# A relation pass whose gates are multiplied on ScalarE and whose sums are added two groups later

## What was changed

In the relation pass:

- `one_hot` compares all 8 tiles in one instruction (128 x 1536), without the gates.
- A new function `weigh` on ScalarE multiplies each of the 8 tiles of `hot`, in place, by the edges' gates. TensorE waits for it (`weighed`) instead of the compare, and VectorE waits for the weighing of two groups back before it overwrites `gate`.
- VectorE's list becomes `[(one_hot, 0), (add, 2)]`: the compare of group n stands before the additions of group n - 2.
- `add_up` and `add` go by halves: TensorE counts `summed` after 4 tiles and after 8, and VectorE counts `added` after each two windows. A half of `add_up(n)` waits only for its own half of `added`.
- The four register loads of a group stand together ahead of its additions.

In the MLP pass:

- The lift moves from VectorE to ScalarE, behind a drain in `outer_normalise`.
- The gates' bias is added by TensorE, one more product for each tile. `gate_logits` falls away.
- `bend` and `gates` become one ScalarE piece, two steps after the transposition. The table is stored one step earlier.

```diff
@@ rel_pass
             def gather(n):
-                wait(pool, s.summed, n - RING + 1)
+                wait(pool, s.summed, 2 * (n - RING + 1))
...
             def one_hot(n):
                 dve.wait_ge(s.gathered[n % RING], landed(sh, n))
+                wait(dve, s.weighed, n - 1)
                 gated(types[:, n, :], n % RING)
                 nc.vector.tensor_reduce(gate[:, n % 2, :], mask[:, :, :], AX.X, ALU.add)
                 dve.drain()
-                wait(dve, s.summed, n - HALF + 1)
-                for t in range(T):
-                    end = nc.vector.tensor_scalar(hot[:, n % HALF, t, :], p_keys[:, :], key[:, n, t:t + 1], gate[:, n % 2, t:t + 1], ALU.is_equal, ALU.mult)
-                end.then_inc(s.onehot, 1)
+                wait(dve, s.summed, 2 * (n - HALF + 1))
+                nc.vector.tensor_tensor(hot[:, n % HALF, :, :], tiled(key[:, n, :], T, KEYS), over_tiles(p_keys[:, :], T, KEYS), ALU.is_equal).then_inc(s.onehot, 1)

             def add(n):
-                dve.wait_ge(s.summed, n + 1)
+                at = [dve.value_load(ring_i[0:1, v:v + 1], min_val=0, max_val=MARGIN - R) for v in range(n * PAIRS, (n + 1) * PAIRS)]
                 for w in range(PAIRS):
-                    v = n * PAIRS + w
-                    first = dve.value_load(ring_i[0:1, v:v + 1], min_val=0, max_val=MARGIN - R)
-                    part = net.ring[:, bass.ds(first, KEYS)]
+                    if w % 2 == 0:
+                        dve.wait_ge(s.summed, 2 * n + w // 2 + 1)
+                    part = net.ring[:, bass.ds(at[w], KEYS)]
                     nc.vector.tensor_tensor(part, part, p_sum[w // 2][:, w % 2, 0:KEYS], ALU.add)
                     end = dve.drain()
-                end.then_inc(s.added, 1)
+                    if w % 2:
+                        end.then_inc(s.added, 1)
...
-                drive(sh, [(add, 1), (one_hot, 0)], pieces(True))
+                drive(sh, [(one_hot, 0), (add, 2)], pieces(True))
...
+            def weigh(n):
+                act.wait_ge(s.onehot, n + 1)
+                for t in range(T):
+                    slot = hot[:, n % HALF, t, :]
+                    end = nc.scalar.activation(slot, slot, ACT.Copy, scale=gate[:, n % 2, t:t + 1])
+                end.then_inc(s.weighed, 1)
...
-                drive(sh, [], pieces)
+                drive(sh, [(weigh, 0)], pieces)
...
             def add_up(n):
-                pe.wait_ge(s.onehot, n + 1)
-                wait(pe, s.added, n)
-                for t in range(T):
...
+                pe.wait_ge(s.weighed, n + 1)
+                for half in range(2):
+                    if n:
+                        pe.wait_ge(s.added, 2 * (n - 1) + half + 1)
+                    for t in range(half * T // 2, (half + 1) * T // 2):
...
+                    end.then_inc(s.summed, 1)
@@ mlp_pass
-            def lift(unit):
...
-            def gate_logits(unit):
...
-            def gates(unit):
...
             def outer_normalise(unit):
...
+                act.drain()
+                wait(act, s.stored[k], 16 * (unit.u // 2))
+                nc.scalar.activation(stage[:, k, 0:unit.tiles, 0:F], net.x[:, tiles_of(unit), :], ACT.Identity, bias=one_col[:, 0:1]).then_inc(s.lifted, 1)
...
-            def bend(unit):
...
+            def gates(unit):
+                act.wait_ge(s.gate_product, unit.u + 1)
+                nc.scalar.activation(curve[:, 0:unit.tiles, :], p_gate(unit)[:, 0:unit.tiles, :], ACT.Tanh, scale=0.5).then_inc(s.gate_read, 1)
+                act.drain()
+                nc.scalar.activation(stage[:, unit.u % 2, 0:unit.tiles, F:GATED], curve[:, 0:unit.tiles, :], ACT.Identity, scale=0.5, bias=half_col[:, 0:1]).then_inc(s.tab_done, 1)
...
             def gate_product(unit):
...
-                    end = nc.tensor.matmul(p_gate(unit)[:, i, :], new_of(unit)[:, i, :], net.rel_gate[:, :], start=True, stop=True)
+                    nc.tensor.matmul(p_gate(unit)[:, i, :], new_of(unit)[:, i, :], net.rel_gate[:, :], start=True, stop=False)
+                    end = nc.tensor.matmul(p_gate(unit)[:, i, :], net.ones_row[:, :], gate_b[:, :], start=False, stop=True)
```

More of the change, by code:

```diff
@@ L1543, in add_up @@
             def add_up(n):
[L1545 to L1551 removed]
+                pe.wait_ge(s.weighed, n + 1)
[3 more added lines that the diff above has]
+                    for t in range(half * T // 2, (half + 1) * T // 2):
+                        w, lead_in = divmod(t, T // PAIRS)
+                        end = nc.tensor.matmul(p_sum[half][:, w % 2, 0:KEYS], rows[:, n % RING, t, 0:F], hot[:, n % HALF, t, :],
+                                               start=(lead_in == 0), stop=(lead_in == T // PAIRS - 1))
+                    end.then_inc(s.summed, 1)
             def turn_x(unit):
@@ L1659, in mlp_pass @@
         pu = s.ps("pu", [P, UNIT, P])
-        logit = s.sb("logit", [P, UNIT, R])
+        gate_b = s.sb("gate_b", [1, R])
+        half_col = s.sb("half_col", [P, 1])
+        one_col = s.sb("one_col", [P, 1])
         curve = s.sb("curve", [P, UNIT, R])
@@ L1905, in outer_factors @@
                 dve.drain().then_inc(s.outer_factored, 1)
-            def lift(unit):
-                m, k = unit.tiles, unit.u % 2
-                dve.wait_ge(s.normed, unit.u + 1)
-                wait(dve, s.stored[k], 16 * (unit.u // 2))
-                nc.vector.tensor_scalar(stage[:, k, 0:m, 0:F], net.x[:, tiles_of(unit), :], 1.0, None, ALU.add).then_inc(s.lifted, 1)
-            def gate_logits(unit):
-                m = unit.tiles
-                dve.wait_ge(s.gate_product, unit.u + 1)
-                nc.vector.tensor_tensor(logit[:, 0:m, :], p_gate(unit)[:, 0:m, :], over_tiles(net.rel_gate_bias[:, :], m, R), ALU.add).then_inc(s.gate_logits, 1)
-            def gates(unit):
-                m = unit.tiles
-                dve.wait_ge(s.curved, unit.u + 1)
-                nc.vector.tensor_scalar(stage[:, unit.u % 2, 0:m, F:GATED], curve[:, 0:m, :], 0.5, 0.5, ALU.mult, ALU.add)
-                dve.drain().then_inc(s.tab_done, 1)
             steps = [(copy_w2t, WEIGHTS_FIRST + 2), (lambda unit: lift_weights(unit, 0), WEIGHTS_FIRST + 4), (lambda unit: lift_weights(unit, 1), WEIGHTS_FIRST + 5),
-                     (fold_gates, WEIGHTS_FIRST + 6), (join, 6), (inner_factors, 8), (node_affine, 9), (residual, 11), (outer_factors, 13),
-                     (lift, NORMED_AT), (gate_logits, OfTable(2)), (gates, OfTable(4))]
+                     (fold_gates, WEIGHTS_FIRST + 6), (join, 6), (inner_factors, 8), (node_affine, 9), (residual, 11), (outer_factors, 13)]
             nc.vector.memset(minus[:, :], -1.0)
+            nc.vector.memset(one_col[:, :], 1.0)
+            nc.vector.memset(half_col[:, :], 0.5)
             nc.vector.memset(eps[:, :], EPS)
@@ L2006, in outer_normalise @@
                     tile = net.x[:, unit.first + t, :]
-                    end = nc.scalar.activation(tile, tile, ACT.Identity, scale=scales[:, k, t:t + 1], bias=shifts[:, k, t:t + 1])
-                end.then_inc(s.normed, 1)
+                    nc.scalar.activation(tile, tile, ACT.Identity, scale=scales[:, k, t:t + 1], bias=shifts[:, k, t:t + 1])
+                act.drain()
+                wait(act, s.stored[k], 16 * (unit.u // 2))
+                nc.scalar.activation(stage[:, k, 0:unit.tiles, 0:F], net.x[:, tiles_of(unit), :], ACT.Identity, bias=one_col[:, 0:1]).then_inc(s.lifted, 1)
             def copy_new(unit, fast):
@@ L2027, in slow @@
                 drive_units(sh, [(copy_x, 2), (inner_root, 7), (inner_normalise, 9), (node_gelu, 10), (outer_root, 12), (outer_normalise, NORMED_AT),
-                                 (lambda unit: copy_new(unit, False), OfTable(1)), (bend, OfTable(3))])
+                                 (lambda unit: copy_new(unit, False), OfTable(1)), (gates, OfTable(2))])
             pick(act, net, fast, slow)
@@ L2085, in turn_x @@
                     wait(pe, s.joined, unit.u)
-                    wait(pe, s.gate_logits, early_up_to(unit.u - 2 if fast else unit.u - 1))
+                    wait(pe, s.gate_read, early_up_to(unit.u - 2 if fast else unit.u - 1))
                 for t in range(unit.tiles):
@@ L2109, in turn_new @@
                     pe.wait_ge(s.pre, 2 * sh.NG)
-                    wait(pe, s.gate_logits, unit.u - 1)
+                    wait(pe, s.gate_read, unit.u - 1)
                 else:
```

17 lines of the change are left out of this document (5 added, 12 removed).

## What the kernel has to compute

```python
loop_message = h @ loop_weight
xw = jnp.einsum('ni,rio->rno', h, W)
msg = xw[rel, src] + bias_term[rel]
gate = jax.nn.sigmoid(jnp.sum(msg * gw[rel], axis=-1) + gate_bias[rel, 0])
agg = jax.ops.segment_sum(msg * gate[:, None], dst, num_segments=n_nodes)
return jax.nn.relu(agg + loop_message)
```

## Baseline

| what | value |
|---|---|
| median of the runs | 4932.7 us |
| the profiled execution: its own time, its span | 4932.65 us, 4930.9 us |
| first attention pass, about 48 to 1118 us: PE, DVE, ACT, POOL busy | 774.81, 583.01, 115.00, 784.39 us |
| MLP pass, about 1118 to 2230 us | 901.50, 979.69, 899.96, 802.23 us |
| relation pass, about 2230 to 3880 us | 720.54, 670.35, 62.37, 804.10 us |
| second attention pass, 3880 us to the end | 760.65, 610.86, 157.22, 767.10 us |
| granted TensorE clock in these four stretches | 0.65, 0.93, 0.68, 0.62 |

### Profiler output for the unedited kernel

The page is one execution under the profiler, slowest core; times in us unless marked ns, Lnnn a source line. Parts: engine busy times, 40 slices in busy tenths (PEclk is TensorE's granted clock), DMA queues, the critical chain, the costliest instruction groups (busy, mean ns, idle before and its releaser), DMA issues. The chain is left out here.

```text
span 4930.9 us, 56065 instructions
## 1 busy us (share of the span) xinstructions
PE 3180.4 (64%) x15914; PEld 2923.8 (59%) x15914; DVE 2866.6 (58%) x6664; ACT 1243.1 (25%) x3270; POOL 3169.7 (64%) x3336
## 2 busy tenths in 40 slices
PE   5777777776888888882444444444445577777776
PEld 4766676665777777772444343434445466666675
DVE  5555555556989999984334444444443456556555
ACT  0011010115888888881000000000000011111111
POOL 5777777766777777746754554554540577777775
PEclk7666666667999999996667676766767666666656
DMA  6555555545555555532211111111110344444442
GB/s 181 168 164 168 172 167 171 166 131 165 174 171 172 173 172 171 174 111 53 56 45 39 41 41 39 40 41 40 39 38 3 101 111 113 113 110 116 111 112 72
DMA packets 283848, 548.18 MB, mean 111 GB/s; under 512 B 108232, under 2 KB 163275, under 8 KB 283516
## 3 DMA queue, kind: packets, MB, share of 16 engines
q0 software_dynamic: 119664, 283.58, 22.6%
q1 hardware_dynamic: 156940, 256.65, 15.9%
q10 hardware_dynamic: 6912, 4.13, 0.3%
HBM read 469.24 MB, written 74.85 MB: 110 GB/s over the span
## 5 line engine op out<-in xcount | busy, mean ns | idle before, releaser
L865 POOL DMA_INDIRECT rows<-gat_table,src_i x1662 | 1570.3, 945 | 521.2 <-issue 518.1
L1327 POOL DMA_INDIRECT rows<-gated_table,src_i x831 | 784.8, 944 | 672.5 <-PE p_sum L1549 418.3
L1549 PE MATMUL p_sum<-hot,rows 128*128 128x192 f32 x1664 | 486.1, 474 | 866.4 <-DVE hot L1367 866.4
L1549 PEld LDWEIGHTS p_sum<-hot,rows 128*128 128x128 f32 x1664 | 456.8, 299 | 891.3 <-DVE hot L1367 891.3
L1762 POOL DMA_INDIRECT rows<-mlp_table,src_i x831 | 791.1, 952 | 289.2 <-issue 288.3
L1170 PE MATMUL p_adc<-adw,hot_t 128*128 128x8 f32 x3328 | 646.5, 332 | 501.0 <-DVE hot_t L905 500.5
L1170 PEld LDWEIGHTS p_adc<-adw,hot_t 128*128 128x128 f32 x3328 | 632.4, 292 | 564.1 <-DVE hot_t L905 562.0
L1178 PE MATMUL p_sum<-rows,hot 128*128 128x133 f32 x3328 | 745.3, 411 | 3.1 <-DVE rows L931 2.9
L1178 PEld LDWEIGHTS p_sum<-rows,hot 128*128 128x128 f32 x3328 | 700.8, 312 | 4.1 <-DVE rows L931 3.9
L1376 DVE TENSOR_TENSOR acc_t<-acc_t,p_sum 128x192 f32 x416 | 147.4, 354 | 767.4 <-PE p_sum L1549 493.2
L2052 PE MATMUL p_sum<-hot,rows 128*128 128x128 f32 x3328 | 449.6, 300 | 174.8 <-ACT rows L1971 174.8
(11 more groups left out here) (288 smaller groups left out, 3545.8 us busy)
## 6 DMA issues: line engine op xcount, KB each, us to landing
drow<-in_dst_rows SPq DMA_DIRECT2D x208, 512.0 KB
hot_table<-hot SPq DMA_DIRECT2D x104, 512.0 KB, 2.9
hot<-hot_table SPq DMA_DIRECT2D x104, 512.0 KB, 4.1
rows<-gat_table,src_i POOLq DMA_INDIRECT x1662
eat<-in_edge_t SPq DMA_DIRECT2D x104, 128.0 KB, 4.2
rows<-mlp_table,src_i POOLq DMA_INDIRECT x831, 2.9
rows<-gated_table,src_i POOLq DMA_INDIRECT x831, 2.5
gat_table<-tab SPq DMA_DIRECT2D x23, 274.0 KB, 3.4
```

The costliest lines, as they stand in the source:

```text
L865: pool.indirect_dma_start(out=rows[:, n % RING, t, :], out_offset=None, in_=net.gat_table[:, :], in_offset=bass.IndirectOffsetOnAxis(ap=ne ...
L1327: pool.indirect_dma_start(out=rows[:, n % RING, t, :], out_offset=None, in_=net.gated_table[:, :], in_offset=bass.IndirectOffsetOnAxis(ap= ...
L1549: end = nc.tensor.matmul(p_sum[w // 2][:, w % 2, 0:KEYS], rows[:, n % RING, t, 0:F], hot[:, n % HALF, t, :], start=(t % (T // PAIRS) == 0) ...
```

## Forecast, written ahead of the run

VectorE and TensorE taking turns bound the relation pass (13.57 us a group). With the turn broken, 4932.65 - 446.5 (relation pass) + 4.5 (its end) - 1 (MLP pass) gave 4490 us, range 4450 to 4560.

## Timing with the edit

Run time went down by 9.1%.

| what | before | after |
|---|---|---|
| median, measured side by side (4 runs each) | 4933.1 us (4929.8 to 4935.3) | 4482.8 us (4477.2 to 4492.9) |
| ratio, 95% interval | | 0.909 [0.907, 0.911] |
| the profiled execution: its own time, its span | 4932.65, 4930.9 us | 4477.16, 4475.4 us |
| first gather of the relation pass to first gather of the next pass | 2255.9 to 3855.4: 1599.5 us | 2258.0 to 3400.6: 1142.6 us |
| first gather of the MLP pass to first gather of the relation pass | 1122.4 to 2255.9: 1133.5 us | 1124.5 to 2258.0: 1133.5 us |

The change is 9.1% faster. The forecast was 4490 us (4450 to 4560). The span is 455.5 us shorter, and the relation pass alone 456.9. The MLP pass gives nothing, and the rest (+2.1 ahead of the MLP pass, -0.7 behind the relation pass) belongs to no edit.

A forecast was written before the change was run, and what follows sets the result against it.

The forecast's parts named there:

- Compare: VectorE, relation pass: one compare of 1536 elements takes 1.75 us instead of 3.17, saving 1.42 us a group.
- Loads: VectorE, relation pass: of 2.6 us for four register loads, 0.85 stays exposed behind the compare; bounds 0.5 and 2.6.
- Weighing: ScalarE, relation pass: gate multiplication at 0.35 us a tile, 2.8 us for eight, bounds 2.2 and 3.8; mostly hidden.
- Order and detours: Relation pass: additions two groups back break VectorE's and TensorE's turn; each unit's products and residual take 32.25 us.
- Copy groups: Relation pass: two groups a unit whose weighing queues behind a waiting ScalarE copy, 9.0 us each, 18.0 together.
- rival with GpSimd's floor: Relation pass: warmer sums or overlapping loads let consumers catch up, GpSimd sets the pace; 4465 us, chance 0.15.
- The end: Relation pass's last units: the 62.5 us chain stays, plus 4.5 us for additions and loads behind an uncovered residual.
- MLP: MLP pass: runs at GpSimd's pace, so moved steps count only at its end; -1 us, bounds -3 and +3.
- The difference as a whole: Whole kernel: 446.5 us less to the last group's sums, 4.5 more at the pass's end, 1 less in MLP.
- The price of the gates on VectorE, +36 us: Relation pass: keeping the gate multiplication on VectorE costs 3.6 us a unit, about 36 us above the forecast.
- "The loads don't hide", 114 us for ten units: Relation pass rival: unhidden register loads add 1.75 us to 6.5 intervals a unit; 4615 us, chance 0.19 for exposed loads.
- "So the consumers lose about 2 us a unit": Relation pass: consumers need 87.0 us a unit, GpSimd 84.9; the ring of 8 groups absorbs the difference.

The follow-up runs named there:

- MLP part alone: The kernel before, its relation pass kept, with only the MLP pass as changed; measured 4937.0 us, ratio 1.001.
- all pieces later: The changed kernel with copies, residual, factors, root, normalisation, evacuation and kept copy each one step later; measured 4448.7 us, ratio 0.902.
- without gathers: The changed kernel with one gather instead of eight a group in the relation pass from the 9th group on; measured 4448.6 us.
- second profile: The changed kernel measured and profiled once more, nothing altered; median 4478.9 us, relation pass 1146.1 us.

## Afterwards

### Why the prediction was right

The time came out 7 us below the forecast, and for its reasons: the turn broke, the pass fell to near GpSimd's pace, the MLP part was worth nothing. That it came so close is in part luck, since errors of opposite sign cancelled within a unit. The steps one by one:

- **Compare.** 1.75 us forecast by the line through two sizes, 1.754 measured.
- **Loads.** 0.85 us exposed forecast, 0.84 to 0.86 measured; the range's end of 2.6 is what stands bare at the pass's end (2.68). The additions' steps were 0.51, 0.57 (across the halves) and 0.51 us, and not 0.47.
- **Weighing.** 0.35 us a tile and 2.8 for eight forecast; eight take 2.87. One instruction lasts 442 ns, and they overlap.
- **Order and detours.** The first detour's sums start 146.4 us after the first gather (147 forecast). In the mean of ten units a detour is 32.6 us (32.25 forecast), the next group 6.7 (6.35), a catch-up group 5.7 (5.4), the group with the evacuation 11.2 (11.45, and between 9.7 and 12.7 in single units). The catch-up groups, 3.5 a unit, were put 1.1 us a unit too low.
- **Copy groups.** Here the sum had its wrong term: 9.0 us each, two a unit. They took 7.8 (`copy_new`) and 7.4 us (`copy_x`) in the mean, 15.2 instead of 18.0. In eleven of the twenty the sums ran at full clock, 2.84 us instead of the 4.95 that the forecast had put in, and ten of these eleven took 6.7 us. The others, at the lower level for all or part of their sums, took 8.1 to 9.7. Together a unit came to 85.7 us (start of sums 2404.4 to 3261.2, ten units), not 87.0, and that is 13 of the 15 us by which the last group came earlier than forecast (1075.6 us after the first gather, and 1090.5). The clock is the mechanism of the rival with GpSimd's floor; it set in on part of the groups.
- **The end.** Sums of the last group to the next pass's gather: 67.0 us, 62.5 before; 4.5 more, as forecast, and where it was forecast: between the reciprocal and the factors of the last unit but one now stand the four bare loads and the additions, 5.1 us instead of 0.5.
- **MLP.** -1 forecast; 0 between the two profiles, +3.4 in the median of the MLP part alone, which is not clear of noise.
- **The difference as a whole.** The sum had -443 and the span shows -455.5. Of these 12.5 us, -14.9 are from the starts of sums, +1 from the MLP pass, and +1.4 lie outside both.

Where the prediction's text was wrong though its number was not:

- **The price of the gates on VectorE, +36 us, has the wrong sign** (-18). The step that failed was to add 1.42 us to 6.5 intervals. A longer compare also covers more of the loads, so the exposed 0.85 goes, and what remains is some 0.4 on 6.3 short intervals a unit, 2.4 us instead of 9.2. Against it stand 3.4 us that come back where a weighing had stood in the way, in a copy's group and in the detour (5.6 had been put in), and some 7 us behind the units that the prediction had not counted. The prediction had both numbers, the exposed 0.85 and the longer cover, and didn't put them together. The trace agrees here with the Trainium skill (ScalarE: Activation LUTs, "Rules for kernel authors"), which would have the multiplication on VectorE. With all pieces later the place made no gain either way (4448.7 and 4452.3 us).
- **"The loads don't hide", 114 us for ten units,** supposed 1.75 us more on 6.5 intervals a unit. The count was right (6.3 were short), the size was not: with the loads apart one stays covered and three are bare, 0.85 us more, and a part of it vanishes in the longer intervals. 37 us for ten units came out.
- **"So the consumers lose about 2 us a unit"** has the right sign, but their own pace is 84.9 us, as without gathers, not 87.0. Beside GpSimd they take 85.6 in one profile and 85.9 in the other (compare to compare). Units of unlike length are a likely reason: between the first detour and the last VectorE waits 6.7 us for rows (5.1 in the second profile), nearly all of it at the end of units of nine groups, and falls behind in units of eight. In the second profile that is not enough to explain the difference, and the clock of single groups differs too, so the cause is not shown.
- **The floor of 4465 us was too high.** It kept the last unit's chain as it stood. Moving the pieces shortened that chain too, and the kernel with all pieces later is at 4448.7.

What stays open: it was not found why TensorE's clock rises in one catch-up group and not in another.

### What to carry to other kernels

Break the turn before shortening its parts: the joint compare with ScalarE's weighing cost 150 us inside the turn. Outside it the same pair still cost 14 to 18 us against the old gated compares, so the gain of 450 us is that of order, halves and joint loads, and the move of the gates to ScalarE had no part in it. When two engines have come to the same pace, price further edits by which of them waits (here the wait for gathered rows, 67 us, then 237), and look at the end of the pass, where a lag of one step was worth three times what it was in all the units. And an instruction that covers register loads is not paid in full: 1.42 us more of compare cost 0.42.

### What the hardware showed

- Four register loads in a row on VectorE's queue cost 2.68 us with nothing ahead, 0.85 us behind one instruction of 1.75 us, and nothing visible behind eight that take 3.17 us: they go on beneath what runs.
- Sixteen instructions of 128x192 on TensorE took 2.84 us at clock 1.00, with 1.07 us of idle time before them, and 4.56 us at 0.61 with 5.92 us before. Right behind a unit's products they took 2.77.
- Eight ScalarE multiplications of 128x192 with a pointer as scale last 0.44 us each and end in 2.87 us together.
